# Turning the gate product with 32 transposes of 32 partitions, without a trip through DRAM

### What is the reference?

```python
def reference(x, cond_8, W_base, b_base, As, Bs, W_up, b_up, W_gate, b_gate, W_down, b_down):
    # x (32, 128, 512) f32, cond_8 (32, 8); As (8, 16, 512), Bs (8, 512, 16)
    # W_up, W_gate (8, 1024, 512), W_down (8, 512, 1024)
    h = einsum('btc,erc->bter', x, As)
    lora = einsum('bter,eor,be->bto', h, Bs, cond_8)
    x = x + (einsum('btc,oc->bto', x, W_base) + b_base) + 2.0 * lora
    expert = argmax(cond_8, axis=-1)
    up = einsum('bsd,bhd->bsh', x, W_up[expert]) + b_up[expert][:, None, :]
    gate = einsum('bsd,bhd->bsh', x, W_gate[expert]) + b_gate[expert][:, None, :]
    hidden = silu(up) * gate
    return x + einsum('bsh,bdh->bsd', hidden, W_down[expert]) + b_down[expert][:, None, :]
```

### What does the change do?

The DRAM tensor `hid_scratch`, its store and its loads, their semaphores and the buffers `hid_t` and `last_hid_t` go. Each half's product is turned by 16 transposes of 32 partitions by 128 elements; piece (i, j) reads partitions 32i to 32i+31 of `hidden` and writes partitions 32j to 32j+31 of `hid_turned`, already in the order that the down product reads. ScalarE and VectorE split `hid_turned` directly.

```diff
             def step(s, n, start=None, ahead_ends=False):
                 if start is None or start >= 3:
                     store(s - 3, 1 - n)
-                if start != 0:
-                    load_hidden(s - 1, 1 - n, hid_t, start != 1)
...
-                store_turned_hidden(s, n)
...
-            def hidden_high(s):
-
-                act.wait_ge(hid_loaded, s * 16 * NQ + 16 * NQ)
+            def hidden_high(s, n):
+
+                act.wait_ge(hid_turn_done, s * 2 + 2)
                 act.wait_ge(down_used, s * DN)
-                nc.scalar.activation(hid_hi[:, :].rearrange("p (k i a) -> p i k a", k=KH, i=NQ),
-                                     hid_t[:, :].rearrange("p (i k a) -> p i k a", k=KH, i=NQ), ACT.Copy).then_inc(hid_hi_ready, 1)
+                nc.scalar.activation(hid_hi[:, :], hid_turned[n][:, :], ACT.Copy).then_inc(hid_hi_ready, 1)
...
-            def turn_hidden(s, n, half, first=False):
+            def turn_hidden(s, n, half):
 
                 dve.wait_ge(h_ready, s * 2 + (half + 1))
-                if half == 0 and not first:
-                    dve.wait_ge(hid_stored[n], (s - n) * 8)
-                nc.vector.transpose(hid_turned[n][:, :].rearrange("p (j k a) -> p k j a", j=NQ, k=KH)[:, half * KD:(half + 1) * KD],
-                                    hidden[:, :].rearrange("p (k j b) -> p k j b", k=KD, j=NQ)).then_inc(hid_turn_done, 1)
-
-            def hidden_low(s):
+                cols = slice(half * KD * P, (half + 1) * KD * P)
+                for i in range(NQ):
+                    rows = slice(i * QUAD, (i + 1) * QUAD)
+                    for j in range(NQ):
+                        turned_block = nc.vector.transpose(
+                            hid_turned[n][j * QUAD:(j + 1) * QUAD, cols].rearrange("a (k i b) -> a k i b", k=KD, i=NQ)[:, :, i],
+                            hidden[rows, :].rearrange("b (k j a) -> b k j a", k=KD, j=NQ)[:, :, j])
+                turned_block.then_inc(hid_turn_done, 1)
+
+            def hidden_low(s, n):
 
                 dve.wait_ge(hid_hi_ready, s + 1)
-                by_quad = "p (k i a) -> p i k a"
-                nc.vector.tensor_tensor(hid_lo[:, :].rearrange(by_quad, k=KH, i=NQ),
-                                        hid_t[:, :].rearrange("p (i k a) -> p i k a", k=KH, i=NQ),
-                                        hid_hi[:, :].bitcast(F32).rearrange(by_quad, k=KH, i=NQ), ALU.subtract).then_inc(hid_lo_ready, 1)
+                subtract(hid_lo[:, :], hid_turned[n][:, :], hid_hi[:, :]).then_inc(hid_lo_ready, 1)
```

More of the change, by code:

```diff
@@ L71, in program @@
     x1_dram = nc.dram_tensor("x1_scratch", (B, P, KD * S), F32, kind="Internal").ap()
-    hid_dram = nc.dram_tensor("hid_scratch", (2, P, H), F32, kind="Internal").ap()
     nat_dram = nc.dram_tensor("nat_scratch", (B, NQ, QUAD, NQ, P), F32, kind="Internal").ap()
@@ L145, in program @@
         x1_1, act_up = over(xg_at + 4 * 2 * D, "early_", [D, N])
-        last_hid_t = place("last_hid_t", H, offset=xg_at + 4 * 2 * D)
         resid, result_0, result_1 = over(hs_at, "row_", [D, D, D])
         result = [result_0, result_1]
-        hid_turned_0, hid_t = over(xg_at + 4 * GS * D, "late_", [H, H])
+        hid_turned_0, = over(xg_at + 4 * GS * D, "late_", [H])
         x1_split_1, = over(xs_at, "x1_split_odd", [2 * D], F32R)
@@ L188, in program @@
         q_seeded, silu_ready, h_ready = sem("q_seeded"), sem("silu_ready"), sem("h_ready")
-        hid_turn_done, hid_loaded = sem("hid_turn_done"), sem("hid_loaded")
-        hid_stored = [sem(f"hid_stored{n}") for n in range(2)]
+        hid_turn_done = sem("hid_turn_done")
         hid_hi_ready, hid_lo_ready = sem("hid_hi_ready"), sem("hid_lo_ready")
@@ L286, in store @@
                 sp.dma_start(out[bass.ds(sample, 1)].rearrange("a t d -> t (a d)"), result[n][:, :]).then_inc(stored[n], 16)
[L288 to L300, removed]
             def step(s, n, start=None, ahead_ends=False):
@@ L336, in _ @@
             load_resid(B - 1)
-            load_hidden(B - 1, 1, last_hid_t, False)
             store(B - 3, 1)
@@ L503, in seed_gate, with tail_hidden_high @@
                 seed(s, 2 * half + 1, run)
-            def hidden_high(s):
-                act.wait_ge(hid_loaded, s * 16 * NQ + 16 * NQ)
+            def hidden_high(s, n):
+                act.wait_ge(hid_turn_done, s * 2 + 2)
                 act.wait_ge(down_used, s * DN)
-                nc.scalar.activation(hid_hi[:, :].rearrange("p (k i a) -> p i k a", k=KH, i=NQ),
-                                     hid_t[:, :].rearrange("p (i k a) -> p i k a", k=KH, i=NQ), ACT.Copy).then_inc(hid_hi_ready, 1)
-            def tail_hidden_high(s, n, turned_rows):
-                act.wait_ge(hid_loaded, s * 16 * NQ + 16 * NQ)
+                nc.scalar.activation(hid_hi[:, :], hid_turned[n][:, :], ACT.Copy).then_inc(hid_hi_ready, 1)
+            def tail_hidden_high(s, n):
+                act.wait_ge(hid_turn_done, s * 2 + 2)
                 act.wait_ge(early_ready, B * EARLY)
-                nc.scalar.activation(tail_hi[n][:, :].rearrange("p (k i a) -> p i k a", k=KH, i=NQ),
-                                     turned_rows[:, :].rearrange("p (i k a) -> p i k a", k=KH, i=NQ), ACT.Copy).then_inc(hid_hi_ready, 1)
+                nc.scalar.activation(tail_hi[n][:, :], hid_turned[n][:, :], ACT.Copy).then_inc(hid_hi_ready, 1)
             def silu(s, half, free):
@@ L568, in step @@
                 if start is None or start >= 2:
-                    hidden_high(s - 2)
+                    hidden_high(s - 2, n)
                 if start is None or start >= 3:
@@ L615, in _ @@
             step(B - 1, 1, last=True)
-            tail_hidden_high(B - 2, 0, hid_t)
+            tail_hidden_high(B - 2, 0)
             def last_down(s):
@@ L624, in _ @@
             finish(B - 3, 1)
-            tail_hidden_high(B - 1, 1, last_hid_t)
+            tail_hidden_high(B - 1, 1)
             finish(B - 2, 0)
@@ L841, in hidden_low @@
-            def hidden_low(s):
-                dve.wait_ge(hid_hi_ready, s + 1)
-                by_quad = "p (k i a) -> p i k a"
-                nc.vector.tensor_tensor(hid_lo[:, :].rearrange(by_quad, k=KH, i=NQ),
-                                        hid_t[:, :].rearrange("p (i k a) -> p i k a", k=KH, i=NQ),
-                                        hid_hi[:, :].bitcast(F32).rearrange(by_quad, k=KH, i=NQ), ALU.subtract).then_inc(hid_lo_ready, 1)
-            def tail_hidden_low(s, n, turned_rows):
+                cols = slice(half * KD * P, (half + 1) * KD * P)
@@ L851, in tail_hidden_low @@
+            def tail_hidden_low(s, n):
                 dve.wait_ge(hid_hi_ready, s + 1)
[L852 to L855, removed]
+                subtract(tail_lo[n][:, :], hid_turned[n][:, :], tail_hi[n][:, :]).then_inc(hid_lo_ready, 1)
@@ L902, in step @@
                     seed_down(s - 2, n, word // 256)
-                    hidden_low(s - 2)
+                    hidden_low(s - 2, n)
                 if start is None or start >= 3:
@@ L909, in step @@
                     dve.wait_ge(x1_stored[1], 16 * 4)
-                turn_hidden(s, n, 0, start is not None and start < 2)
+                turn_hidden(s, n, 0)
                 if not last:
@@ L935, in last_down @@
                 seed_down(s, n, run)
-                tail_hidden_low(s, n, hid_t if s < B - 1 else last_hid_t)
+                tail_hidden_low(s, n)
                 with dve.If(word % 2 > 0):
```

### What did one profiled run look like?

How to read it: one execution, slowest core, us unless ns; L and a number is a source line. 1 busy time by engine, 2 the same in 40 slices (tenths; PEclk the granted TensorE clock), 3 DMA queues, 4 the chain that set the end, 5 groups by cost and what they waited for, 6 DMA issues and landing times.

```text
span 664.8 us, 11219 instructions
## 1 busy us (share of the span) xinstructions
PE 658.4 (99%) x2888; PEld 541.5 (81%) x2888; DVE 366.3 (55%) x504; ACT 299.7 (45%) x433; POOL 54.1 (8%) x109
## 2 busy tenths in 40 slices
PE   9999999999999999999999999999999999999997
PEld 6888888888888888888888888888888887888885
DVE  4878887652357264736334736334648594635633
ACT  5232333322456364635335535336556674536532
POOL 0000000003002000300000300000313130100000
PEclk9999999999999999999999999999999999999999
DMA  8487988748978865885335884337879898843222
GB/s 285 130 252 252 313 265 253 210 132 267 314 235 270 286 189 174 280 269 176 110 110 188 291 275 146 110 110 223 286 260 384 279 370 295 267 152 118 96 95 95
DMA packets 78419, 146.49 MB, mean 220 GB/s; under 512 B 7105, under 2 KB 43074, under 8 KB 76482
## 3 DMA queue, kind: packets, MB, share of 16 engines
q1 hardware_dynamic: 59040, 82.79, 39.4%
q0 software_dynamic: 13888, 54.53, 24.2%
q10 hardware_dynamic: 5474, 9.00, 3.9%
HBM read 104.35 MB, written 41.94 MB: 220 GB/s over the span
## 4 chain that ended last, share of the span: by engine, by line
PE 91%; DMA 5%; DVE 1%; SPq 1%; issue 1%; ACT 0%; DVEq 0%
PE bank L951 31%; PE bank L952 30%; PE bank L953 30%; DMA row<-nat_scratch 2%; DMA hid_scratch<-late 1%; DMA l_raw<-l_w 1%; DMA last_hid_t<-hid_scratch 1%; DMA hid_scratch<-late_odd 0%; SPq L300 0%; DVE hidden L831 0%; DVE hid_tail L853 0%; DVE hid_split L845 0%; ACT hid_tail L516 0%; SPq L220 0%; DVE late L838 0%
## 5 line engine op out<-in xcount | busy, mean ns | idle before, releaser
L493 ACT ACTIVATE bank<-bias 128x512 f32 (+1 forms) x128 | 76.6, 600 | 100.2 <-DVE hidden L831 75.3
L951 PE MATMUL bank<-w_hi,x_split_even 128*128 128x512 f32 x256 | 99.7, 389 | 0.0
L953 PE MATMUL bank<-w_hi,x_split_even 128*128 128x512 f32 x256 | 99.6, 389 | 0.0
L952 PE MATMUL bank<-w_lo,x_split_even 128*128 128x512 f32 x256 | 99.6, 389 | 0.0
L951 PE MATMUL bank<-w_hi,x_split_odd 128*128 128x512 f32 x256 | 99.6, 389 | 0.0
L952 PE MATMUL bank<-w_lo,x_split_odd 128*128 128x512 f32 x256 | 99.6, 389 | 0.0
L953 PE MATMUL bank<-w_hi,x_split_odd 128*128 128x512 f32 x256 | 99.6, 389 | 0.0
L951 PE MATMUL bank<-w_hi,hid_split 128*128 128x512 f32 x240 | 93.5, 390 | 0.6 <-DVE hid_split L845 0.6
L953 PE MATMUL bank<-w_hi,hid_split 128*128 128x512 f32 x240 | 93.4, 389 | 0.0
L952 PE MATMUL bank<-w_lo,hid_split 128*128 128x512 f32 x240 | 93.4, 389 | 0.0
L509 ACT ACTIVATE hid_split<-late 128x1024 fp32r<-128x1024 f32 x30 | 31.8, 1061 | 130.8 <-PE bank L953 76.6
(11 more groups left out here) (118 smaller groups left out, 880.2 us busy)
## 6 DMA issues: line engine op xcount, KB each, us to landing
raw<-l_w POOLq DMA_DIRECT2D x42, 512.0 KB, 5.9
raw_late<-l_w POOLq DMA_DIRECT2D x42, 512.0 KB, 8.8
late<-hid_scratch SPq DMA_DIRECT2D x124, 128.0 KB, 3.0
nat_scratch<-turned SPq DMA_DIRECT2D x32, 256.0 KB, 4.9
bias<-l_b POOLq DMA_DIRECT2D x8, 1024.0 KB, 7.6
hid_scratch<-late SPq DMA_DIRECT2D x16, 512.0 KB, 4.0
row<-nat_scratch SPq DMA_DIRECT2D x32, 256.0 KB, 3.3
hid_scratch<-late_odd SPq DMA_DIRECT2D x16, 512.0 KB, 4.6
```

The lines of the kernel that those rows point to most:

```text
L493: nc.scalar.activation(q_ps[q][:, :], bias[:, bass.ds((run % 2) * BIAS + q * N, N)], ACT.Copy).then_inc(q_seeded, 1)
L951: nc.tensor.matmul(dst, still_hi, moving_hi, start=first and not onto, stop=False, skip_group_check=onto)
L952: nc.tensor.matmul(dst, still_hi, moving_lo, start=False, stop=False, skip_group_check=onto)
L953: return nc.tensor.matmul(dst, still_lo, moving_hi, start=False, stop=last, skip_group_check=onto)
```

### What were the times without the change?

| what | value |
|---|---|
| median time of 3 runs | 665.62 us (665.53 to 667.26) |
| profiled execution | 666.53 us, span 664.8 us |
| TensorE busy | 658.4 us, 99% of the span, granted clock 1.0 |
| VectorE busy | 366.3 us, 55% |
| ScalarE busy | 299.7 us, 45% |
| DMA | 146.49 MB, mean 220 GB/s |

### What was expected?

TensorE was taken to bound the kernel: 665.6 us plus 5.5 us of stalls less 1.5 us of removed waits gave 669.6; predicted 669.5 us, between 664.2 and 677, with chance 0.60 of slower by over 0.3%.

### Did it help?

New time over old: 1.0874, so slower.

The changed kernel takes 724.05 us (median of 4 runs, 723.91 to 725.0) against 665.89 us before: a ratio of 1.0874, 95% interval 1.0862 to 1.0887. It is 58 us slower.

The account below looks back on a forecast made before the run.

Parts of the forecast that it names:

- The failed step: VectorE's 16 pieces a half: each starts some 0.07 us before the last ends, 0.22 us a piece, 3.6 us a half.
- Most samples absorb it, two do not: 5.8 us more VectorE work a sample stalls TensorE only in two steps splitting weights twice, 2.5 and 3 us.
- At most 1.5 us are to be had: TensorE's waits for turned hidden rows, 0.9 and 0.6 us, are all the removed DRAM trip costs; the rest is hidden.

### Why was the prediction wrong?

**The main cause.** The kernel became 58 us slower because turning one half now takes VectorE 5.05 us instead of 0.71 us, and this happens twice in each of 32 samples: VectorE's busy time rises by 263 us, and what it does can no longer be hidden behind TensorE in the second stage. From 150 to 705 us, near the end of the second stage, VectorE is now busy 514.7 of 555 us; in the kernel before it was busy 260.2 of the 515 us from 150 us to the end. With the trip left out but one transpose a half kept, the kernel took 664.3 us; with the trip kept but the same transposes cut into 16 pieces, 738.2 us.

**The failed step: the pieces follow each other without overlap.** The forecast had each piece start about 0.07 us before the last had ended, as the larger operations of the kernel before do, and counted 0.22 us a piece and 3.6 us a half. Measured were 0.315 us and 5.05 us. The duration of a piece (0.303 us) was estimated well (0.29 us); the overlap was not there. The larger operations all work on the same 128 partitions, so their rows did not show what a change of partitions costs. With pieces that write to the partitions they read, the four of each group of 32 partitions in a row (the grouped order below; it leaves out the moving of blocks to other partitions), a half took 3.58 us and the kernel 678.8 us; with those same pieces in an order that changes the group each time, 5.05 us and 723.5 us. So what holds a piece back is the change of the group from one instruction to the next, not the writing across groups. The Trainium skill, "VectorE: DVE Perf Modes", section "Two Vector instructions with no wait between them", says that an instruction whose first partition lies in another quadrant (32 partitions) than that of the last read or write in the same memory starts only when all earlier ones have finished. The two orders agree with it: 0.32 us against 0.19 to 0.24 us from start to start. In the changed kernel each piece writes to another group than the piece before it, and all of them start 0.31 to 0.32 us apart, also those that read the same group as the last.

**"Most samples absorb it, two do not".** The forecast had TensorE wait for the low part of the next x1 in just two steps, those that split weights both for the down product and for the next gates, 2.5 and 3 us. This was right for the 3.6 us a half that was forecast: in the grouped order, with 3.58 us, TensorE waited for that low part twice, 2.8 us each, in the two steps named (the forecast had it want the first at 517.9 us and get it at 520.4; it stood still from 519.2 to 522.0). It fails for 5.05 us: 8.7 us more a sample in place of 5.8 leaves VectorE no reserve, and in the changed kernel TensorE waits at each of the seven switches of weights and for some plain samples too, 39 us in all on VectorE.

**What a stall costs: the term that was missing.** The forecast priced a stall at its length. In the grouped order 5.5 us were foreseen and 14.5 us came (678.8 - 664.3). There were 5.6 us of waits for x1, and 2.2 us more at a third place, the tail, where the last sample's down weights are split behind its transposes. After each of these three waits TensorE ran below full clock for a few microseconds. Windows of 4 us of the kernel with the grouped order, around its first stall (length, busy time and count of PE, PEld, DVE, ACT and POOL, granted clock, DMA share, GB/s):

```profile
518.00:522.00 4.00, 1.21 (x7) 0.68 (x5) 3.93 (x16) 1.24 (x3) 0.00 (x0) 1.00 0.95 382
522.00:526.00 4.00, 4.00 (x11) 3.12 (x12) 3.85 (x17) 2.08 (x3) 0.00 (x0) 0.61 0.17 67
526.00:530.00 4.00, 4.00 (x18) 3.34 (x17) 2.43 (x3) 3.34 (x5) 0.00 (x0) 0.96 0.41 150
```

A clock of 0.61 in 4 us loses 1.6 us of TensorE's time; the sum over the second stage is 5.1 us in the grouped order and 13.7 us in the changed kernel (the sum of 4 us times one less the clock, over windows from 150 us to TensorE's last matmul; about 1 us of the 13.7 falls into waits, where it costs nothing). The slow stretches followed all three waits of over 2 us in the grouped order and seven of ten in the changed kernel, so a stall does not always bring this price. The Trainium skill, "TensorE: Matmul & The Clock Gate", Part 1, says that the array's clock is halved when it has been idle and that activity releases it again. Where a slow stretch came, the rows agree, with matmuls starting every 0.43 us in it and every 0.23 us otherwise. Waits, about 8 us, and clock, 5, leave some 1.5 us of the 14.5 that I did not place. In the changed kernel 39 us of waits and 13 us of clock make 52 of its 59.8 us over the kernel with one transpose a half; the other 8 stay open.

**"At most 1.5 us are to be had".** The forecast held that the trip through DRAM was hidden but for 1.5 us of TensorE's waits. Right for the kernel as it stood: without the trip, and with nothing else changed, it gained 0.3% (0.1 to 0.5%), about 2 us. It is not the trip's worth in a kernel short of VectorE time: with 16 pieces a half in both, the kernel with the trip took 738.2 us and the one without it 724.05 us, 14 us less. The traces point to VectorE's idle time: with the trip it waited 21.5 us for residual rows from DRAM and for ScalarE, which itself waited 32.5 us for the turned rows; without it these waits are gone.

**The range.** The forecast's 664.2 to 677 us rested on one way up, that something more stalls. That the pieces might not overlap was not tried as a case: with 16 pieces at the 0.29 us that the forecast had for one, 4.6 us a half, 64 halves ask VectorE for 64 x (4.6 - 0.71) = 250 us more in a stage of 515 us in which it was already busy for 260. That sum, 510 of 515 us, would have shown that TensorE could not stay the only limit.

### What carries over to other kernels?

Before an off-path operation is split, add up the engine's whole need over the stage at full duration per piece and compare it with the stage's length; an engine at half load has room for twice its work and no more. Order small VectorE operations so that consecutive ones read and write the same 32 partitions wherever the data allows it; between the two orders of the same pieces that alone was 45 us. The changed kernel cannot have them: to put the blocks into place its 16 pieces use each pair of a group read and a group written once, so every piece changes at least one of the two. Price a stall of TensorE by its length and by the slow matmuls that may follow it, here some 1.7 us after each of the three stalls of the grouped order.

### What did the runs show of the hardware?

- A transpose of 32 partitions by 128 elements lasts 0.30 us, against 0.71 us for 128 partitions by 512: a sixteenth of the data at two fifths of the time. A 128x512 float32 tile is turned wholly within VectorE in 5.05 us, by pieces that write to other partitions than they read, which itself costs nothing: 0.303 us whether they do or not.
- Start to start, such pieces are 0.19 to 0.24 us apart within one group of 32 partitions and 0.27 to 0.32 us where the group changes.
- 2.38 us in which TensorE stood still were followed by 3.4 us at a granted clock of 0.53 in one place and by full clock in another of the same kernel; of its ten waits of over 2 us, seven were followed by a slow stretch.
